# Two attention stages of an eight-block kernel: banded attention in steps over three batches, tiled-softmax attention in pairs of units

### What is the reference?

```python
# second block: two layers of banded attention (8 heads of 64) and a gated MLP
h = shift_token(x); q, k, v = split(h @ wqkv)
q = l2norm(q) * qs; k = l2norm(k) * ksc
q, k = rotary_xpos(q, k)
# a query at i sees the keys j with i - 64 <= j <= i
x = x + local_attention(q, k, v) @ wo

# fifth block: 16 heads of 64, keys in 4 tiles of 64
for kj, vj in tiles:
    s = einsum(q, kj) * 64 ** -0.5
    m_new = maximum(m, s.max(-1));  p = exp(s - m_new)
    alpha = exp(m - m_new)
    l_new = alpha * l + p.sum(-1)
    o = (alpha * o + p @ vj) / l_new      # divided at every tile
return o @ Wo
```

### What was edited?

In the flash stage two units (the two query tiles of four heads) form a pair with a slot of its own: maxima, running maxima, factors and decays are kept 32 wide, so that the small VectorE operations run once for two units; the maxima and shifts run over two banks at once. A step works on the scores of one pair, the exponentials and sums of the pair before, and the transposes and values of the pairs two and three steps back, across the edge of a batch as well. The last projection is done in two parts behind values of a later batch, the copy of x goes from VectorE to ScalarE and has two slots, and the first batch's projection uses four banks in turn. Three steps drain the pipeline.

In the banded stage a step projects batch x0, scores and exponentiates batch x1, and finishes batch x2. All transposed probabilities go through banks 4 to 6, and the transposed heads and the last projection share bank 7 with the values. Where a wait was met at the start by a semaphore counted up, it is left out for the first batches.

```diff
+    NP = H // HG
...
-        xb = p.sb("x_batch", [P, T])
+        forget = p.sb("forget", [P, 32])
+        xb = p.sb("x_batch", [P, 2, T])
         qk2 = p.sb("qk_featmajor", [P, 2, 2, CB, T])
         v2 = p.sb("v", [P, 2, TPB, C])
-        S = p.sb("probs", [P, 2, HG, T])
+        S = p.sb("probs", [P, 2, 2, HG, T])
         SW = p.sb("weighted", [P, 2, HG, T])
         PT = p.sb("weighted_keymajor", [P, 2, HG * TPB, P])
-        OT = p.sb("heads_out_featmajor", [P, CB, T])
...
+        FIRST = (0, 4, 1, 5, 2, 6, 3, 7, 8, 10, 9, 11)
...
+        def of_pair(op, b, slot, before, j, stage, *rest):
+            if j >= stage:
+                if b is not None:
+                    op(b, slot, j - stage, *rest)
+            elif before is not None:
+                op(before, 1 - slot, j - stage + NP, *rest)
...
+                def last_projection(slot, parts):
+                    for n in parts:
+                        t, c = n // CB, n % CB
+                        mm = nc.tensor.matmul(k.bank[6][:, 256 + t * D:256 + (t + 1) * D], OT[:, slot, c, t * P:(t + 1) * P],
+                                              wo[:, c, :], start=c == 0, stop=c == CB - 1)
+                    return mm
...
+                    if u == 1 and j % 2 == 0 and not (isinstance(b, int) and b == 0):
+                        mm = last_projection(1 - slot, range(4 * j, 4 * j + 8))
+                    mm.then_inc(heads, 1)
+                def step(b, slot, behind, before, j):
+                    fill(behind, slot, 3 * j)
+                    of_pair(turn, b, slot, before, j, 3, 1)
+                    if not (isinstance(b, int) and b == 0 and j == 0):
+                        of_pair(score, b, slot, before, j, 0, 0)
+                    of_pair(values, b, slot, before, j, 3, 0)
+                    fill(behind, slot, 3 * j + 1)
+                    if not (isinstance(b, int) and b == 0 and j == 0):
+                        of_pair(score, b, slot, before, j, 0, 1)
+                    of_pair(turn, b, slot, before, j, 2, 0)
+                    fill(behind, slot, 3 * j + 2)
+                    of_pair(values, b, slot, before, j, 3, 1)
...
+                for i, n in enumerate(FIRST):
+                    if i >= 4:
+                        pe.wait_ge(projected, i - 3)
+                    project(0, 0, n, i, k.bank[4 + i % 4])
+                    if i == 3:
+                        pe.wait_ge(projected, 2)
+                        score(0, 0, 0, 0)
+                        score(0, 0, 0, 1)
+                pe.wait_ge(projected, 12)
                 batches(pe, batch)
+                for j in range(3):
+                    step(None, 0, None, B - 1, j)
+                pe.wait_ge(heads_out, B * NP * 2)
+                last_projection(1, range(2 * CB)).then_inc(final, 1)
...
+                def step(b, slot, behind, before, j):
+                    drained(behind, slot, 3 * j)
+                    of_pair(evacuate, b, slot, before, j, 3, 1, 0)
+                    of_pair(exps, b, slot, before, j, 1, 1)
+                    of_pair(evacuate, b, slot, before, j, 3, 1, 1)
+                    of_pair(out, b, slot, before, j, 3, 0)
+                    drained(behind, slot, 3 * j + 1)
+                    of_pair(evacuate, b, slot, before, j, 2, 0, 0)
+                    of_pair(decays, b, slot, before, j, 1)
+                    of_pair(evacuate, b, slot, before, j, 2, 0, 1)
+                    drained(behind, slot, 3 * j + 2)
+                    of_pair(exps, b, slot, before, j, 0, 0)
+                    of_pair(out, b, slot, before, j, 3, 1)
...
+                def maxima(b, slot, j, u):
+                    dve.wait_ge(scores, (b * NP + j) * 2 + u + 1)
+                    vv.tensor_reduce(bm[:, j % 2, 16 * u:16 * u + 16], scores_of(u), AXX, ALU.max)
+                def running_max(b, slot, j):
+                    s = j % 2
                     dve.drain()
                     vv.tensor_tensor_scan(m[:, s, :], forget[:], bm[:, s, :], 0.0, ALU.add, ALU.max)
                     dve.drain()
                     vv.tensor_tensor(later(al, s), sooner(m, s), later(m, s), ALU.subtract)
+                def shift(b, slot, j, u):
+                    n = (b * NP + j) * 2 + u
+                    if not (isinstance(b, int) and n < 4):
+                        dve.wait_ge(weighted, n - 3)
+                    vv.tensor_tensor(blocks(S[:, j % 2, u]), scores_of(u), over(m[:, j % 2, 16 * u:16 * u + 16], T // NJ),
+                                     ALU.subtract).then_inc(shifted, 1)
+                def row_sums(b, slot, j, u):
+                    dve.wait_ge(exped, (b * NP + j) * 2 + u + 1)
+                    vv.tensor_reduce(rs[:, j % 2, 16 * u:16 * u + 16], blocks(S[:, j % 2, u]), AXX, ALU.add)
+                def factors(b, slot, j):
+                    s = j % 2
+                    if isinstance(b, int) and b == B - 1 and j == NP - 1:
+                        dve.drain()
+                    dve.wait_ge(alphas, b * NP + j + 1)
                     vv.tensor_tensor_scan(ls[:, s, :], al[:, s, :], rs[:, s, :], 0.0, ALU.mult, ALU.add)
                     dve.drain()
                     vv.reciprocal(f[:, s, :], ls[:, s, :])
                     dve.drain()
...
+                    of_pair(shift, b, slot, before, j, 1, 1)
+                    of_pair(row_sums, b, slot, before, j, 1, 0)
+                    of_pair(maxima, b, slot, before, j, 0, 0)
+                    of_pair(row_sums, b, slot, before, j, 1, 1)
+                    of_pair(maxima, b, slot, before, j, 0, 1)
+                    of_pair(running_max, b, slot, before, j, 0)
+                    of_pair(shift, b, slot, before, j, 0, 0)
+                    of_pair(factors, b, slot, before, j, 1)
...
@@ window_attention_layer
-        TB = (4, 0)
+        TB = 4
...
+        def batches(eng, step):
+            step(0, None, None)
+            step(1, 0, None)
+            with eng.Fori(2, B) as b:
+                step(b, b - 1, b - 2)
+            step(None, B - 1, B - 2)
+            step(None, None, B - 1)
...
+                def step(x0, x1, x2):
+                    if x2 is not None:
+                        turn_out(x2, 0)
+                        heads_of(x2, 1)
+                    if x0 is not None:
+                        project(x0, 0)
+                    if x1 is not None:
+                        turn_qk(x1)
+                    if x0 is not None:
+                        project(x0, 1)
+                    if x1 is not None:
+                        score(x1, 0)
+                    if x2 is not None:
+                        turn_out(x2, 1)
+                    if x1 is not None:
+                        score(x1, 1)
+                    if x2 is not None:
+                        last_projection(x2)
+                    if x1 is not None:
+                        turn_probs(x0, x1, 0)
+                        heads_of(x1, 0)
+                        turn_probs(x0, x1, 1)
...
+                def step(x0, x1, x2):
+                    if x1 is not None:
+                        move_v(x1)
+                    if x0 is not None:
+                        read_out(x0, 0)
+                    if x1 is not None:
+                        copy_turned(x1, 0)
+                        copy_turned(x1, 2)
+                    if x0 is not None:
+                        read_out(x0, 1)
+                    if x2 is not None:
+                        copy_out(x2, 1)
+                    if x1 is not None:
+                        exponentials(x1, 0)
+                        copy_probs(x1, 0)
+                        exponentials(x1, 1)
+                        copy_probs(x1, 1)
+                        copy_out(x1, 0)
...
+                def step(x0, x1, x2):
+                    if x0 is not None:
+                        load_x(x0)
+                    if x1 is not None:
+                        normalised(x1)
+                    if x2 is not None:
+                        out(x2, 0)
+                        copy_probs(x2, 1)
+                    if x1 is not None:
+                        rotated(x1)
+                    if x2 is not None:
+                        out(x2, 1)
+                    if x1 is not None:
+                        copy_turned(x1)
+                    if x0 is not None:
+                        norms(x0, 0)
+                    if x1 is not None:
+                        banded(x1, 0)
+                        maxima(x1, 0)
+                    if x0 is not None:
+                        norms(x0, 1)
+                    if x1 is not None:
+                        banded(x1, 1)
+                    if x2 is not None:
+                        add_y(x2)
+                    if x1 is not None:
+                        maxima(x1, 1)
+                        copy_probs(x1, 0)
...
```

(131 more changed lines are left out.)

313 lines of the change are left out of this document (102 added, 211 removed).

### Where does the old version spend its time?

The page is one execution under the profiler, slowest core; times in us unless marked ns, Lnnn a source line. Parts: engine busy times, 40 slices in busy tenths (PEclk is TensorE's granted clock), DMA queues, the critical chain, the costliest instruction groups (busy, mean ns, idle before and its releaser), DMA issues. The chain is left out here.

```text
span 5362.6 us, 75658 instructions
## 1 busy us (share of the span) xinstructions
PE 4220.5 (79%) x19773; PEld 2678.0 (50%) x19773; DVE 3846.1 (72%) x6816; ACT 2401.0 (45%) x4956; POOL 2812.2 (52%) x2705
## 2 busy tenths in 40 slices
PE   5999999999577667658778875588888867888884
PEld 4777777777466456547335553233333323333332
DVE  5766766666465356456227776699999969999995
ACT  3545545454133233223224443266666625666661
POOL 2555555555333143133002223089999908999991
PEclk8989988888677767678879997699999978999997
DMA  1000000000000000000000000000000000000000
GB/s 47 8 8 8 8 8 8 9 7 8 14 0 0 19 0 0 7 4 0 22 16 1 1 1 14 8 0 0 0 0 0 0 7 0 0 0 0 0 0 12
DMA packets 89933, 33.17 MB, mean 6 GB/s; under 512 B 77888, under 2 KB 85968, under 8 KB 88784
## 3 DMA queue, kind: packets, MB, share of 16 engines
q1 hardware_dynamic: 89680, 30.15, 2.4%
HBM read 24.86 MB, written 5.24 MB: 6 GB/s over the span
## 5 line engine op out<-in xcount | busy, mean ns | idle before, releaser
L2878 POOL TENSOR_TENSOR dBx<-dtx,b_row 128x1024 f32<-128x1024 f32 x512 | 1219.8, 2383 | 3.9 <-ACT b_row L2844 3.9
L2912 DVE TENSOR_TENSOR_SCAN h<-banks,dBx 128x1024 f32<-128x1024 f32 x512 | 1168.5, 2283 | 18.5 <-ACT banks L2838 18.5
L2796 PE MATMUL banks<-hc,ident 128*128 128x512 f32 x2048 | 964.4, 593 | 0.0
L2838 ACT ACTIVATE banks<-dt,A 128x510 f32<-128x510 f32 x1024 | 661.6, 682 | 3.6 <-DVE h L2912 3.6
L2844 ACT ACTIVATE b_row<-banks 128x512 f32<-128x512 f32 x512 | 305.9, 598 | 574.2 <-PE banks L2780 574.2
L2796 PEld LDWEIGHTS banks<-hc,ident 128*128 128x128 f32 x2048 | 388.6, 190 | 272.5 <-issue 247.1
L2920 DVE TENSOR_TENSOR hc<-h,banks 128x768 f32<-128x768 f32 x512 | 478.5, 935 | 9.9 <-ACT c_row L2849 6.6
L2887 POOL TENSOR_TENSOR hc<-h,c_row 128x256 f32<-128x256 f32 x512 | 376.7, 736 | 55.1 <-ACT c_row L2849 28.7
L2780 PE MATMUL banks<-bc_lo,selectors 128*128 128x512 bf16 x1024 | 391.3, 382 | 0.0
L2779 PE MATMUL banks<-bc_hm_c,selectors 128*128 128x512 bf16 x512 | 197.3, 385 | 186.8 <-DVE hc L2920 186.8
L801 POOL TENSOR_TENSOR weighted<-probs,f 128x1024 f32<-128x1024 f32 x64 | 121.8, 1903 | 359.0 <-DVE f L844 359.0
(11 more groups left out here) (411 smaller groups left out, 9319.3 us busy)
## 6 DMA issues: line engine op xcount, KB each, us to landing
delta_blocks<-A_turned SPq DMA_DIRECT2D x256, 8.0 KB, 1.5
inv_turned<-delta_blocks SPq DMA_DIRECT2D x256, 8.0 KB, 1.7
blocks<-delta_blocks SPq DMA_DIRECT2D x32, 64.0 KB, 2.1
delta_blocks<-blocks_inv SPq DMA_DIRECT2D x32, 64.0 KB, 1.9
wh<-in_l1f_wh SPq DMA_DIRECT2D x1, 2048.0 KB, 8.3
wqkv<-in_l0f_wqkv SPq DMA_DIRECT2D x2, 768.0 KB, 4.1
residual<-in_x SPq DMA_DIRECT2D x1, 1024.0 KB, 4.7
wv<-in_l0a_wv SPq DMA_DIRECT2D x1, 1024.0 KB, 7.2
```

The lines of the kernel that those rows point to most:

```text
L2796: i = nc.tensor.matmul(k.bank[e], k.ident[:], hc[:, s, e, :], start=False, stop=False)
L2838: i = nc.scalar.activation(a3[:, :, 1:], d3[:, :, 1:], ACT.Exp, scale=mem["A"][:, e, bass.ds(n, 1)])
L2878: nc.gpsimd.tensor_tensor(dBx[:, s % NS], dtx[:, :, bass.ds(c * SCH, SCH)], across(bsb[:, s % NS, :], SE), ALU.mult).then_inc(q["dbx_ready ...
L2912: v.tensor_tensor_scan(flat(h[:, s % NS]), flat(k.banks[:, at:at + SE, :]), flat(dBx[:, s]), 0.0, ALU.mult, ALU.add).then_inc(q["scanned"], 1)
```

### What were the times without the change?

| | |
|---|---|
| profiled execution | 5364.76 us, span 5362.6 us, mean granted clock 0.869 |
| TensorE busy (matmul) | 4220.5 us, 79% |
| VectorE busy | 3846.1 us, 72% |
| ScalarE busy | 2401.0 us, 45% |
| GpSimd busy | 2812.2 us, 52% |
| banded stage, final additions (L1511) | 16, from 1513.4 to 2220.1 us |
| flash stage, weightings (L801) | 64, from 2812.7 to 3243.8 us |

### What did the forecast say?

TensorE was to bind the flash stage at about 5.75 us a unit, a chain of 33 to 35 us the banded step. Gains of 65 and 110 us, together 175 off 5346, gave 5170 us, range 5090 to 5250.

### Did it help?

The changed kernel takes 5078.41 us (median of four runs, 5070.0 to 5089.03); the kernel before took 5347.58 us (5333.31 to 5357.66). The ratio is 0.95, with a 95% interval of 0.9471 to 0.9528. The profiled execution took 5070.0 us; the old kernel's took 5364.76 us, more than any of its four timed runs, so the two profiles differ by more (294.6 us of span) than the medians do.

The account below looks back on a forecast made before the run.

Parts of the forecast that it names:

- TensorE's 5.5 us a unit as a floor: Flash stage: TensorE's busy time of 5.5 us a unit should bind once the wait for the weighting goes.
- 0.25 us of seams: Flash stage: seams bring TensorE's 5.5 us a unit to about 5.75 us.
- a flash gain of 65 us: Flash stage sum: 70 us from shorter units, about 10 from the prologue, about 15 back for draining.
- TensorE's wait for the weighted probabilities: Old flash stage: transposes wait 89.4 us for them, mostly the rest of TensorE's time; the change should remove this wait.
- The first projection, spread over four banks: Flash stage start: the four-bank prologue gives about 10 us more gain.
- The draining of the deeper pipeline: Flash stage end: the three steps of draining take about 15 us back.
- a chain of 33 to 35 us a step: Banded stage: normalising, rotating, transposing, scores, maxima and exponentials in two halves stay in sequence, 33 to 35 us a step.
- TensorE's 32 us: Banded stage: TensorE's busy time is 32 us of a batch, below the chain of 33 to 35 us.
- 110 us of gain: Banded stage: about 7.5 us over 16 batches is 120 us, less about 10 for extra partial steps.
- The old step: Banded stage before the change: a batch was taken as 250/6 = 41.7 us.
- The clock, which the prediction left as it was: Banded stage: the granted clock of 0.68 could rise with shorter waits or fall with denser work; left unchanged.
- The side of no gain: Banded banks 4 to 7 and in-order waits make 44 us a batch, flash gains only 20: 5366 us; same 0.03, slower 0.03.

### Why was the prediction right in direction and wrong in size?

**The main cause of the gain.** The new order of work keeps TensorE from waiting on the softmax of the same or the preceding unit, and that gives back its clock too. In the flash stage a unit of four heads by 128 queries went from 6.84 to 4.74 us. From the first to the last weighting that is 132.6 us, of which 82.5 are idle time of TensorE (92.15 us before, 9.61 after) and 50.1 are busy time (338.95 and 288.89 us). That stage gained 144 us between the profiles, and 141 us when it alone was changed (5196.9 us). With the transposes moved ahead of the scores, and nothing else undone, the kernel took 5221.6 us, so all of that gain was gone. The banded stage gave about 120 us, by shorter waits and a higher clock as well; with the end of the older batch taken in one piece at the head of each step the kernel took 5175.7 us.

**The step that failed: TensorE's 5.5 us a unit as a floor.** The prediction took TensorE's busy time in the old profile for its work, added 0.25 us of seams, and came to 5.75 us a unit and a flash gain of 65 us. A unit took 4.74 us, of which TensorE was busy for 4.59. Stretches from the first to the last weighting, 63 units each:

| kernel | us | TensorE busy, us | mean granted clock |
|---|---|---|---|
| before | 431.1 | 338.95 | 0.92 |
| changed | 298.5 | 288.89 | 1.00 |
| changed, small operations once for each unit | 331.6 | 296.77 | 0.98 |
| changed, half of the row sums left out | 294.7 | 288.57 | 1.00 |
| changed, transposes ahead of the scores | 447.1 | 348.96 | 0.85 |
| the same, 720 useless transposes in the gaps | 398.4 | 371.43, of it 82.08 useless | 1.00 |

The old busy time held matmuls at about half speed. The old trace has them: the same 8 transposes and 16 products with v, behind a long wait and behind a short one (start, us; idle before in brackets).

```profile
3028.77 1.97 PE L682 MATMUL banks<-ident,weighted 128*128 128x128 f32 x8 [3.20 <-POOL weighted L801]
3030.67 1.86 PE L697 MATMUL banks<-weighted_keymajor,v 128*64 128x128 f32 x16
...
3036.57 1.09 PE L682 MATMUL banks<-ident,weighted 128*128 128x128 f32 x8 [0.85 <-POOL weighted L801]
3037.59 1.15 PE L697 MATMUL banks<-weighted_keymajor,v 128*64 128x128 f32 x16
```

The lower clock accounts for at most 0.08 x 431.1 = 34 of the 50 us by which the busy time fell. The other 16 us or more stay open; the two stretches do not hold quite the same work (2463 and 2404 matmuls in the records). That such swelling is clock is shown on the changed kernel: with the transposes ahead of the scores the busy time was 348.96 us at 0.85, and with 720 useless transposes in the gaps, less those, 289.35 us at 1.00, and the kernel was by the ratios 47 us faster for them (5173.2 against 5221.6 us). The page "TensorE: Matmul & The Clock Gate" of the Trainium skill, in its section "HAM oscillation — how this bites in real kernels", describes this for waits on a DMA: short bursts of matmuls with such waits between them run at the lower clock each time. This case's trace agrees in kind, with waits on ScalarE and GpSimd: 8 transposes took 1.04 us in work without gaps and 1.94 us behind a gap of 3.35 us, though not behind each gap. The flash unit missed by 1.0 us x 64 = 64 us; that is most of the 79 us by which this stage was under-predicted.

**What bound the old flash stage.** The prediction said that TensorE's wait for the weighted probabilities set the pace, and named VectorE's busy time without giving it a floor. VectorE had little room: in the old trace its maxima started 6.17 us apart (3007.13 and 3013.30) with 0.20 us of waiting, and slower units, up to 9.9 us apart, bring the mean to 6.84. So doing its small operations once for two units is a needed part of the change: without it, in the new order, a unit took 5.26 us and the kernel 5113.6 us, some 35 us slower. With it VectorE has room: with 1.1 us less VectorE work a pair the kernel took 5077.5 us, no change, as TensorE then binds.

**Start and drain of the flash stage.** The first projection, spread over four banks, was put at 10 us of gain and gave 12.4 (43.9 us from VectorE's first instruction to the first weighting, now 31.5). The draining of the deeper pipeline was put at 15 us and cost 1.4: from the last weighting to the first scan it was 256.6 us before and is 258.0 after. That term was 14 us too dear; the likeliest reason, not tried, is that most of what the drain steps hold also stood behind the last scores before.

**The banded stage.** Forecast was a chain of 33 to 35 us a step, from the normalising to the second exponentials, above TensorE's 32 us, and 110 us of gain; the steps take 32.3 us in the first layer and 30.8 in the second (transposes of q and k at 1885.44 and 1916.23), and the gain was 119.5 us between the profiles, 113 to 133 by pairs of kernels. The total came close in part by luck. The old step was read as 41.7 us, six final additions counted in 250 us, where their starts lie 40.3 us apart. TensorE's 32 us were swollen here too: with the same 156 matmuls a step it was busy for 30.4 us at a clock of 0.70 and 30.5 at 0.71 before (1554.80 to 1755.11 and 1982.03 to 2182.95 us, five steps each), and for 27.7 at 0.79 and 25.1 at 0.89 after (1521.73 to 1651.37 and 1897.31 to 2020.40 us, four steps each). The clock, which the prediction left as it was, so gave 2.6 us of a step in the first layer and 5.3 in the second, and the shorter waits 5.0 and 4.1 (idle 9.7 us a step in both layers before, 4.7 and 5.6 after). That the clock is why the same matmuls took less time follows from these figures and was not isolated by a run. Whether the chain sets the step is not shown. Its first part does not hold TensorE: the transposes of the rotated q and k never waited for the rotation (idle 0.0 us from 1500 to 1650 us), and TensorE's longest wait in total is the one for exponentials, 7.8 us.

**The side of no gain.** The single set of banks 4 to 7 and the fixed order over three batches were feared to make a banded step 44 us. They did not: TensorE was idle for 4.7 us of a step in the first layer. Order can bring much of it back, though: a step was 38.9 us with the end of the older batch in one piece.

**The first block.** It is not changed, and ended 31.7 us earlier in the changed kernel's profile, at 1410.0 us against 1441.7. Kernels with the same first block ended it anywhere from 1404.3 to 1441.7 us, so no part of a 5 ms total under some 30 us should be read from one pair of profiles without cutting at fixed instructions.

### What carries over to other kernels?

Do not take TensorE's busy time for its work where the granted clock of that stretch is below 1.0 and it waits between groups: estimate first what the lower clock added (here up to 34 of 339 us), or read the group durations where work is dense. Of two engines that are both nearly full, give each a floor. In a loop over engines put the consumer of a slow chain a step or two behind and fill its place with older or newer work; the depth alone is not enough, as one transpose group placed ahead of the scores undid some 150 us. And after lengthening the pipeline, check the next engine's total: here the order needed VectorE's small operations halved to reach TensorE's floor.

### What was not expected of the hardware?

Adding work made a kernel faster: in the kernel with the transposes ahead of the scores, 720 identity transposes in TensorE's gaps took 47 us off (5173.2 against 5221.6 us), since the granted clock was then 1.00 in place of 0.86.

In the old flash stage VectorE's scan of the running maxima took 191 to 759 ns (median 452) for 16 elements; in the changed kernel 224 to 226 ns for 32. The old trace shows why (timeline, start and duration):

```profile
3007.01 1.90 POOL L801 TENSOR_TENSOR weighted<-probs,f 128x1024 f32<-128x1024 f32 x1 [4.27 <-DVE f L844]
...
3008.49 0.46 DVE L820 TENSOR_TENSOR_SCAN m<-forget,bm 128x16 f32<-128x16 f32 x1
```

GpSimd's weighting ends at 3008.91 us and the scan, with two inputs in SBUF, at 3008.95; in the neighbouring units too they end within 0.05 us of each other (3002.74 and 3002.79, 3015.08 and 3015.12). By these times the scan stood blocked until GpSimd was done. The page "SBUF — State Buffer" of the Trainium skill says in "Who interferes with whom" that a VectorE instruction with two SBUF inputs contends with a GpSimd instruction that reads SBUF, and the later one waits; the trace agrees. The new order has single-input maxima and sums, and shifts that read one input from PSUM, beside the weighting (2753.01 to 2756.78 us, for one), so VectorE is rid of about 0.24 us a unit (431 ns a scan in the old kernel from 2850 to 3200 us, against 192 ns, again for 16 elements, in the kernel with the small operations once a unit). No run here isolates what that alone is worth.
